# Two transformer layers on one core: the causal mask moved from TensorE to GpSimd, first and last slots rebuilt, inputs requested a slot ahead, the order of pieces set by slot

**Profile.** How to read it: one execution, slowest core, us unless ns; L and a number is a source line. 1 busy time by engine, 2 the same in 40 slices (tenths; PEclk the granted TensorE clock), 3 DMA queues, 4 the chain that set the end, 5 groups by cost and what they waited for, 6 DMA issues and landing times. The chain is left out here.

```text
span 1157.3 us, 18114 instructions
## 1 busy us (share of the span) xinstructions
PE 942.8 (81%) x6622; PEld 448.6 (39%) x6629; DVE 725.1 (63%) x2075; ACT 569.3 (49%) x833; POOL 166.3 (14%) x138
## 2 busy tenths in 40 slices
PE   3567878889888898888888869788888879798966
PEld 1122233333333343334444435344444444354444
DVE  3385566576665766657667466575758585766574
ACT  1466755646556555565644434354544536354411
POOL 1000011112111121011211112110101111111123
PEclk9798999999999999998999989998999999999989
DMA  5211211303113030130301302113040404031202
GB/s 198 71 42 33 74 74 33 124 14 106 38 32 124 10 121 27 33 124 1 138 20 48 109 1 71 68 32 107 5 135 1 138 1 138 2 95 36 65 1 73
DMA packets 51940, 74.22 MB, mean 64 GB/s; under 512 B 3312, under 2 KB 49200, under 8 KB 49392
## 3 DMA queue, kind: packets, MB, share of 16 engines
q1 hardware_dynamic: 51824, 72.75, 19.3%
HBM read 55.47 MB, written 17.27 MB: 63 GB/s over the span
## 5 line engine op out<-in xcount | busy, mean ns | idle before, releaser
L437 ACT ACTIVATE prob<-ps 128x1024 f32<-128x1024 f32 (+3 forms) x512 | 421.6, 863 | 241.2 <-PE ps L973 122.4
L987 PE MATMUL ps<-prob,vals 128*32 128x512 f32 (+3 forms) x2048 | 247.8, 557 | 18.7 <-ACT prob L437 7.4
L969 PE MATMUL ps<-q_st,k_st 32*128 32x512 f16 (+3 forms) x1024 | 145.8, 355 | 27.6 <-ACT prob L437 20.8
L827 DVE SCALAR_TENSOR_TENSOR work<-work,ps 128x512 f32<-128x512 f32 x136 | 93.4, 686 | 111.8 <-ACT work L492 111.1
L492 ACT ACTIVATE work<-ps 128x512 f32<-128x512 f32 x136 | 81.3, 598 | 152.5 <-PE ps L1095 151.9
L1115 PEld LDWEIGHTS ps<-down,work 128*128 128x128 f32 x1088 | 143.9, 196 | 25.9 <-issue 9.9
L1115 PE MATMUL ps<-down,work 128*128 128x128 f32 x1088 | 147.0, 281 | 1.0 <-POOL work L412 1.0
L412 POOL TENSOR_TENSOR work<-work 128x512 f32<-128x512 f32 x56 | 74.5, 1330 | 460.9 <-DVE work L833 460.9
L1093 PE MATMUL ps<-f_hi,up_hi 128*128 128x512 f16 x272 | 110.8, 407 | 29.4 <-DVE vals L606 8.6
L412 POOL TENSOR_TENSOR work<-work,gate_cols 128x512 f32<-128x512 f32 x56 | 74.2, 1326 | 399.7 <-DVE work L833 392.3
L1094 PE MATMUL ps<-f_lo,up_hi 128*128 128x512 f16 x272 | 109.1, 401 | 0.0
(11 more groups left out here) (174 smaller groups left out, 944.3 us busy)
## 6 DMA issues: line engine op xcount, KB each, us to landing
k_st<-k_rows SPq DMA_DIRECT2D x16, 512.0 KB, 4.1
q_st<-q_rows SPq DMA_DIRECT2D x16, 512.0 KB, 3.9
work<-g_rows SPq DMA_DIRECT2D x4, 2048.0 KB, 7.4
gate_cols<-g_rows SPq DMA_DIRECT2D x4, 2048.0 KB, 7.9
work<-g_rows SPq DMA_DIRECT2D x4, 1536.0 KB, 7.1
gate_cols<-g_rows SPq DMA_DIRECT2D x4, 1536.0 KB, 7.7
k_rows<-khi SPq DMA_DIRECT2D x32, 128.0 KB, 2.3
q_rows<-qhi SPq DMA_DIRECT2D x32, 128.0 KB, 3.0
```

What stands on the lines that cost most here:

```text
L437: A(prob[:, j % 3, 2 * half:2 * half + 2, q0:SEQ], ps[:, 2 * half:2 * half + 2, q0:SEQ], ACT.Exp, scale=SCORE_SCALE[layer]).then_inc(sems[ ...
L827: V.scalar_tensor_tensor(u[:, k % 2, :], th[:, k % 2, :], 1.0, ps[:, AB, :], ALU.add, ALU.mult).then_inc(a_read, 1)
L969: last = mm(ps[:, hh, q0:SEQ], k_st[head, own, g, kb * P:(kb + 1) * P], q_st[head, own, g, q0:SEQ], start=True, stop=not layer)
L987: last = mm(ps[32 * hh:32 * hh + 32, OB, q0:SEQ], vh, prob[:, j % 3, hh, q0:SEQ], start=kb == 0, stop=kb == NT - 1)
```

**Old kernel.**

- device time, median of 3 runs (us): 1158.83 (1158.04 to 1162.24)
- the profiled execution: its time / its span (us): 1159.41 / 1157.3
- busy in the span (us): TensorE, VectorE, ScalarE, GpSimd: 942.8, 725.1, 569.3, 166.3
- busy between 660 and 1010 us, rounds of the second layer (us): the same engines: 291.57, 233.49, 159.34, 50.03
- granted clock of TensorE between 660 and 1010 us: 0.94
- first and last copy of four heads' sums out of their bank, start (us): 56.4 and 1092.8

**Task.**

```python
# layer 0: attention with latent queries and keys, 8 routed experts (top 2) and 2 shared parts
x = x + L0_attn(layernorm(x))        # softmax over all 512 keys
x = x + L0_ffn(layernorm(x))         # y = sum_e gate_e * (silu(x w1) * (x w3)) w2, plus the shared ones
# layer 1: ternary weights, RMS-normed queries and keys, 6 routed experts (top 2) and 1 shared part
scores = jnp.einsum('bqhd,bkhd->bhqk', q, kr) * scale
causal = jnp.tril(jnp.ones((seqlen, seqlen), dtype=bool))
scores = jnp.where(causal[None, None], scores, -jnp.inf)
probs = jax.nn.softmax(scores, axis=-1)
y = jnp.einsum('bhqk,bkhd->bqhd', probs, vr)
x = x + L1_attn(layernorm(x))
x = x + L1_ffn(layernorm(x))
```

**Modification.**

- In the second layer the two mask matmuls per pair of heads go. After the exponentials of a round GpSimd sets the entries above the diagonal of four 128x128 blocks to zero (`affine_select`), and the values wait for that. The exponentials of such a round are one ScalarE instruction over four heads instead of two over two.
- The input of the next slot is requested in the middle of a slot instead of at its own start. At the program's start the input goes first and two packs of weights go on ScalarE's queue; TensorE runs 24 matmuls on constants; some projections of slot 0 use banks that are free then.
- The last sequence's experts follow within slot 17, each into a bank of its own, and VectorE multiplies them with the gates and adds them; for it the gates make no way through HBM.
- `PLAN` has other numbers, and slots 0, 1, 2, 8, 9, 10, 16, 17 have tables of their own (`SPECIAL`).

```diff
+WARM = 24
+PARTS = (2, 1)
...
+SPECIAL = {
+    0: {0: "a_stats a_norm a_turn a_latent a_rope_k a_key a_rope_q a_split_k a_query a_split_q a_value a_norms a_peak "
+           "a_flag a_shift"},
...
+    2 * BATCH + 1: {0: "x", 1: "f_out01 f_out23", 2: "f_turn f_rms f_project", 3: "x", 4: "x", 5: "f_stats", 6: "x", 7: "x",
+        8: "x", 9: "f_norm x", 10: "f_split", 11: "f_logits f_scores f_choose0 f_choose1 f_choose2 x_last",
+        12: "x+", 13: "x+ x+ x+", 14: "x+", 15: "x+", 16: "x+", 17: "x_last+"},
+    2 * BATCH + 2: {}}
...
+LAST_BANKS = (YB, 0, 1, 2, 3, OB, AB)
+SPARE = dict(a_key={AB: 0}, a_value={BB: 1}, a_rope_q={AB: 2, BB: 3}, a_query={AB: OB})
...
@@ SyncE @@
-                            if i:
-                                sp.wait_ge(sems["att_normed"], at("att_normed", i - 1))
-                                sp.wait_ge(sems["resid_kept"], at("resid_kept", i - 1))
-                            sp.dma_start(x_in[:], rows(i, "prepare", out if layer else t["x"]))\
-                                .then_inc(sems["x_loaded"], 16)
...
+                            if i + 1 < len(slots) and slots[i + 1]["prepare"] is not None:
+                                following = slots[i + 1]["prepare"]
+                                sp.wait_ge(sems["att_normed"], at("att_normed", i))
+                                sp.wait_ge(sems["resid_kept"], at("resid_kept", i))
...
+                                sp.dma_start(x_in[:], rows(i + 1, "prepare", out if following else t["x"]))\
+                                    .then_inc(sems["x_loaded"], 16)
@@ GpSimd @@
+                    def mask(i, j):
+                        kb = j % NT
+                        pool.wait_ge(sems["probs_made"], at("probs_made", i, j + 1))
+                        d = prob[:, j % 3, :, kb * P:(kb + 1) * P]
+
+                        nc.gpsimd.affine_select(out=d, in_=d, compare_op=ALU.is_ge, fill=0.0, base=0,
+                                                pattern=[[0, GH], [1, P]], channel_multiplier=-1)\
+                            .then_inc(sems["probs_masked"], 1)
...
+                            if now["rounds"] == 1 and half % 2 == 0:
+                                mask(n, half // 2)
@@ ScalarE @@
-                        A(prob[:, j % 3, 2 * half:2 * half + 2, q0:SEQ], ps[:, 2 * half:2 * half + 2, q0:SEQ], ACT.Exp,
+                        heads = GH // PARTS[layer]
+                        some = slice(half * heads, (half + 1) * heads)
+                        act.wait_ge(sems["scores_full"], at("scores_full", i, PARTS[layer] * j + half + 1))
+                        A(prob[:, j % 3, some, q0:SEQ], ps[:, some, q0:SEQ], ACT.Exp,
                           scale=SCORE_SCALE[layer]).then_inc(sems["probs_made"], 1)
@@ VectorE, the last sequence @@
+                    def add_gated(i, layer):
...
+                        for e in range(EXPERTS[layer]):
+                            k = SHARED[layer] + e
+                            dve.wait_ge(sems["down_full"], at("down_full", i, k + 1))
+                            settle()
+                            for b in range(NT):
+                                added = V.scalar_tensor_tensor(x_m[:, b, :], ps[:, LAST_BANKS[k], b * P:(b + 1) * P],
+                                                               gate[:, e, b:b + 1], x_m[:, b, :], ALU.mult, ALU.add)
@@ TensorE @@
-                            if layer:
-                                for hh in (2 * half, 2 * half + 1):
-                                    last = mm(ps[:, hh, q0:q0 + P], future[:], identb[:], start=False, stop=True)
...
-                        pe.wait_ge(sems["probs_made"], at("probs_made", i, 2 * j + 2))
+                        if layer:
+                            pe.wait_ge(sems["probs_masked"], at("probs_masked", i, j + 1))
+                        else:
+                            pe.wait_ge(sems["probs_made"], at("probs_made", i, PARTS[layer] * (j + 1)))
```

More of the change, by code:

```diff
@@ L71 @@
+        {1: "a_stats", 5: "a_norm", 8: "a_turn", 9: "a_qkv", 10: "a_square a_rms", 13: "a_rope", 18: "a_gain",
+         20: "a_transpose a_split_k", 21: "a_split_q", 31: "a_shift"}),
     gather=(
[L72 to L75, removed]
+        {0: "f_out01", 3: "f_out23", 5: "f_turn", 6: "f_project", 8: "f_stats", 10: "f_norm", 17: "f_split",
+         20: "f_logits", 21: "f_scores", 26: "f_choose0 f_choose1", 28: "f_choose2", 30: "f_gates"},
@@ new lines @@
+SPECIAL = {
+    0: {0: "a_stats a_norm a_turn a_latent a_rope_k a_key a_rope_q a_split_k a_query a_split_q a_value a_norms a_peak "
+           "a_flag a_shift"},
+    1: {0: "a_stats a_norm", 2: "w_split", 3: "a_turn", 5: "a_latent a_rope_k", 6: "a_key a_split_k",
+        7: "a_value a_rope_q a_query", 8: "a_split_q", 9: "w_ternary", 13: "a_norms", 19: "a_peak", 21: "a_flag",
+        27: "w_turn", 31: "a_shift"},
+    2: {0: "a_stats a_norm", 3: "f_out01", 5: "f_out23 f_turn", 6: "a_turn", 7: "a_latent", 8: "f_project",
+        9: "f_stats", 11: "a_rope_k a_key", 14: "f_norm", 15: "a_split_k a_value", 18: "a_rope_q", 20: "f_split",
+        24: "a_query a_split_q f_logits", 25: "a_norms", 26: "f_scores", 27: "f_choose0",
+        28: "a_peak f_choose1 f_choose2", 31: "a_flag a_shift f_gates"},
+    BATCH: {0: "f_out01 f_out23 f_turn", 1: "a_stats f_project", 2: "f_stats", 5: "f_norm", 9: "a_norm", 10: "f_split",
+        12: "f_logits", 13: "a_turn f_scores f_choose0", 14: "a_qkv", 16: "a_square", 17: "a_rms", 19: "a_rope",
+        22: "x x", 27: "a_gain a_transpose a_split_k f_choose1", 28: "a_split_q", 29: "x x x",
+        30: "x x x x x x_last", 31: "a_shift f_choose2 f_gates"},
+    BATCH + 1: {0: "a_stats f_out01 f_out23 f_turn", 1: "a_norm", 3: "f_project", 4: "f_stats f_norm", 6: "a_turn",
+        7: "a_qkv a_square", 9: "a_rms", 11: "f_split", 12: "f_logits f_scores", 13: "f_choose0 x", 15: "a_rope",
+        17: "f_choose1 x", 20: "f_choose2", 21: "a_gain", 25: "a_transpose", 26: "a_split_k", 27: "a_split_q x x",
+        28: "f_gates", 29: "x x x x x x", 31: "a_shift x_last"},
+    BATCH + 2: {0: "f_out01", 1: "x", 2: "x", 4: "x", 6: "f_out23", 7: "f_turn", 8: "f_rms", 10: "a_stats", 11: "a_norm",
+        13: "f_project", 14: "a_turn f_stats f_norm", 15: "a_qkv f_split", 16: "a_square", 17: "a_rms a_rope",
+        21: "f_logits", 23: "a_gain", 24: "f_scores x", 25: "a_transpose a_split_k a_split_q f_choose0 x x x",
+        26: "f_choose1 x", 27: "x x", 30: "x_last", 31: "a_shift f_choose2 f_gates"},
+    2 * BATCH: {0: "f_out01", 1: "f_out23", 4: "f_turn f_rms f_project", 10: "f_stats", 11: "f_norm", 13: "x",
+        15: "f_split", 17: "f_logits f_scores f_choose0", 18: "x", 21: "x", 23: "f_choose1", 24: "x", 25: "x",
+        26: "f_choose2 x", 28: "x", 31: "f_gates x_last"},
+    2 * BATCH + 1: {0: "x", 1: "f_out01 f_out23", 2: "f_turn f_rms f_project", 3: "x", 4: "x", 5: "f_stats", 6: "x", 7: "x",
+        8: "x", 9: "f_norm x", 10: "f_split", 11: "f_logits f_scores f_choose0 f_choose1 f_choose2 x_last",
+        12: "x+", 13: "x+ x+ x+", 14: "x+", 15: "x+", 16: "x+", 17: "x_last+"},
+    2 * BATCH + 2: {}}
@@ L202, in build @@
             weights=dict(weights_split=(1,), ternary_made=(1,), gain_flag_made=(1,)),
-            rounds=dict(scores_full=(32, 32), probs_made=(32, 32), values_added=(16, 16),
+            rounds=dict(scores_full=(PARTS[0] * ROUNDS, PARTS[1] * ROUNDS), probs_made=(PARTS[0] * ROUNDS, PARTS[1] * ROUNDS),
+                        probs_masked=(0, ROUNDS), values_added=(16, 16),
                         heads_copied=(4, 4)),
@@ L217, in build @@
         pads_made = ctx.enter_context(nc.semaphore("pads_made"))
+        ones_made = ctx.enter_context(nc.semaphore("ones_made"))
+        consts_made = ctx.enter_context(nc.semaphore("consts_made"))
+        vals_made = ctx.enter_context(nc.semaphore("vals_made"))
         pads_placed = ctx.enter_context(nc.semaphore("pads_placed"))
@@ L265, in tile, with pieces @@
             return buf[:, i * P:(i + 1) * P]
[L267 to L279, removed]
+        def pieces(numbers, slots):
+            plan, experts = [], [0] * len(numbers)
+            for n, slot in zip(numbers, slots):
+                halves = []
+                for half in range(2 * ROUNDS):
+                    names, now = [], []
+                    if n in SPECIAL:
+                        names = SPECIAL[n].get(half, "").split()
+                    else:
+                        for stage in ("weights", "prepare", "gather", "experts"):
+                            if slot[stage] is not None:
+                                names += PLAN[stage][slot[stage]].get(half, "").split()
+                    for name in names:
+                        i = numbers.index(n + name.count("+"))
+                        name = name.rstrip("+")
+                        now.append((i, name, experts[i] if name == "x" else 0))
+                        experts[i] += name == "x"
+                    halves.append(now)
```

(135 more changed lines are left out.)

74 lines of the change are left out of this document (31 added, 43 removed).

**Predicted.** TensorE was taken as the busiest engine in the second layer's rounds (291.6 of 350 us). Mask 40, start 10, requests and orders 10 sum to 60, rounded to 64 us saved: 1095 us, range 1062 to 1132.

**After the run.** Change in run time: -7.8%.

| | before | after |
|---|---|---|
| device time, median (us) | 1159.93 (4 runs, 1158.04 to 1162.24) | 1071.20 (4 runs, 1070.60 to 1072.45) |
| ratio after / before, 95% interval | | 0.9225 (0.9202 to 0.9248) |
| the profiled execution: its time / its span (us) | 1159.41 / 1157.3 | 1070.92 / 1068.9 |
| busy (us): TensorE, VectorE, ScalarE, GpSimd | 942.8, 725.1, 569.3, 166.3 | 871.0, 712.6, 557.1, 240.3 |

The forecast was 1095 us (1062 to 1132). The last copy of four heads' sums in each slot cuts the two traces into the same stretches; a slot's length here is the distance of two such copies.

What follows compares the result with a forecast made beforehand.

Steps and rivals of the forecast that it cites:

- slots that fit better: Whole kernel: the reason given for rounding the summed saving from 60 up to 64 us.
- The term of 10 us for requests and orders: Sixteen slots, layer changes included: earlier request of the later inputs and the new orders save 10 us.
- stay and will eat some of the gain: Second-layer rounds: TensorE's waits for VectorE remain, so 40 of the mask's 56 us are credited.
- The term of 40 us for the mask: Second-layer rounds: 256 pairs of mask matmuls at 0.22 us, 56 us, leave TensorE; 40 us credited.
- the low end of the bound: GpSimd: one 128x512 selection bounded by its copy (0.61 us) and its product (1.38 us) of that size.
- room on GpSimd: Second-layer slots: sixteen selections take 10 to 23 us of about 60 us, beside six products and a copy.
- the strongest way to slower: GpSimd: selections queue behind products waiting for VectorE, values hold TensorE 0.6 us in 128 rounds, 77 us; about 1172 us.
- sixteen products of 1.38 us: GpSimd, per slot: the upper bound for sixteen selections, given as 23 us.
- exponentials of 24 in a slot of about 60 us: Second-layer rounds: one-piece exponentials come to about 6 us a group, 24 a slot, called half of it.
- The start: Slot 0: the earlier input request is worth 5 us, spare banks and warm matmuls perhaps 5 more.
- the end: Last slot: experts need no gate transfer, but VectorE adds the gates after them; counted 0.

**Why the prediction came close, and which steps of it failed.**

The time fell from 1159.9 to 1071.2 us, 88.7 us, where 64 were forecast; it lies in the range. That the sum came near is luck: of its three terms the mask was put at 40 us and is worth about 17, and the orders with the requests were put at 10 us and gave more than 45. A further 4 us, for "slots that fit better", rested on no row.

The main cause is the new order of the pieces together with the earlier request of the input. In slots 3 to 7, where all stages are in the first layer and there is no mask, the span lost 45.9 us of 88.4. Mean length of one such slot:

| | old order | new order |
|---|---|---|
| input requested at the slot's start | 72.9 us (the kernel before) | 73.5 us |
| input requested a slot ahead | 72.7 us | 63.7 us (the change) |

Neither shortens these slots by itself. In the old order TensorE stood in front of pieces whose input VectorE had not finished: per slot 2.4 us for the router's normed input, 1.7 us for the values, 1.0 us for the bound on the norms. That is 5.1 of the 9.2 us per slot; smaller waits and 1.5 us less of TensorE's busy time make up the rest. The new order removes these waits, but it puts the statistics of the input first, and with the late request VectorE stood 8.1 us per slot waiting for the data; that kernel took 1175.5 us.

**The term of 10 us for requests and orders failed.** It rested on no row. The two together gave 45.9 us in slots 3 to 7 alone, and putting back only the second layer's old orders cost 36.6 us. The waits of TensorE for VectorE stood in the trace before, and in the first layer they were what a new order could remove; the forecast only said of the second layer that they "stay and will eat some of the gain".

**The term of 40 us for the mask failed.** The step was: 56 us of matmuls leave the busiest engine, GpSimd has room, credit 40. The price of the matmuls was not what was wrong: 32 pairs per slot at 0.22 us are 7.0 us, and TensorE's busy time fell by 9.0 us per slot. A selection takes 0.66 us, at the low end of the bound. But room on GpSimd as a share of time said nothing of its turn. With the mask moved and nothing else changed the kernel took 1181.9 us, 17.5 us more than before: the selections stood behind expert products which waited for VectorE, and TensorE waited 18.2 us for them in four slots. The forecast named this as the strongest way to slower, with 0.6 us in every round and a time of 1172 us; with the old orders it is what happens, as 18 waits of 1.0 us in the mean in 64 rounds. The new orders of the second layer put five of seven experts into the last third of the slot, and TensorE's waits for selections are 3.8 us in four slots, against 20.5 us with the old orders. Mean length of slots 11 to 15 with the early request:

| | old orders | new orders |
|---|---|---|
| mask on TensorE | 61.8 us | 59.7 us |
| selection on GpSimd | 65.2 us | 57.7 us |

In the changed kernel, putting the mask back on TensorE costs 17.2 us (1088.4 us; 13.0 to 25.2 us over its three runs). That is what the move is worth, less than half of the credit, and only with these orders. Of the 9.0 us per slot that TensorE was relieved of, 2.0 us shorten the slot: the engine then waits longer for VectorE, 3.5 instead of 0.3 us per slot for one operand of the router's matmuls (`f_lo`) alone. VectorE is as busy (43.3 of 57.7 us, TensorE 44.0).

Two figures beside the sum were loose: sixteen products of 1.38 us are 22 us and not 23, and exponentials of 24 in a slot of about 60 us are two fifths and not half. After the change they took about 5 us a group (1.88, 1.46, 1.03 and 0.60 us for the four widths), 20 us a slot.

**The start came near.** Ten us were forecast for slot 0; the first scores start 6.7 us earlier, and the rounds of slot 1 end 10.95 us earlier. **So did the end.** Zero was forecast, and the stretch after the last rounds is 0.6 us shorter. The parts of the start, those of the end, and the own tables of slots 8 to 10 (7.0 us less) were not tried one by one.

**What to carry to other kernels.**

Where every engine takes its pieces in one fixed order, count an engine's room by what stands in front of the new work, not by its busy share: a selection of 0.66 us cost up to 2 us of waiting, behind a product that had its own wait. Moving work off the busiest engine and reordering were one change here: in the second layer's old orders the move measured as a loss, and in the first layer the new order without the early request gained nothing. An early request is worth what the order does with it. Where two engines slow each other, the order also sets which of their instructions meet.

**What the runs showed of the hardware that was not expected.**

GpSimd's work lengthens some of VectorE's. In the changed kernel a VectorE instruction on 128x4 elements, 0.17 us elsewhere, took 1.26 us while a GpSimd product ran over the same stretch, and another took 0.55 us beside a selection:

```profile
859.60 0.64 POOL L434 TENSOR_SCALAR_AFFINE_SELECT prob<-prob 128x512 f32<-128x512 f32 x1
859.71 0.55 DVE L619 TENSOR_SCALAR rs<-rs 128x4 int32<-128x4 int32 x1
...
1029.08 1.27 POOL L458 TENSOR_TENSOR work<-work 128x512 f32<-128x512 f32 x1 [1.06 <-DVE work L895]
...
1029.11 1.26 DVE L620 TENSOR_SCALAR rs<-rs 128x4 int32<-128x4 int32 x1
```

It is not all of VectorE's work: `work<-work,ps` on 128x512, with one input in SBUF (the engines' working memory) and one in PSUM (the banks that TensorE writes), took its usual 0.69 us from 1027.53 us, beside the product that ran from 1026.74 to 1028.01 us.

With 80 selections VectorE was busy 216.3 us in slots 11 to 15, without them 204.7 us: 0.15 us per selection on average. The Trainium skill, page "SBUF — State Buffer", section "SBUF: two separate sides", says that a GpSimd instruction and a VectorE instruction in a two-port mode, or one with two inputs in SBUF against a GpSimd instruction that reads SBUF, take a shared pair of ports as an exclusive lock for a whole instruction, and that the other one blocks. The trace agrees: the VectorE instruction that began 0.03 us after the product ended 0.02 us after it (1030.37 and 1030.35 us), and the one with an input in PSUM was not held. Which mode the held instruction ran in, the trace does not tell.

The same thing stands in the first layer of the kernel before. In the slot from 294.59 to 366.85 us four VectorE instructions on 128x4 or 128x32 elements met a GpSimd product or addition and took 1.19 to 1.30 us each instead of 0.16 to 0.22; the first of them:

```profile
314.61 1.28 POOL L412 TENSOR_TENSOR work<-work 128x512 f32<-128x512 f32 x1 [0.91 <-DVE work L833]
314.65 1.27 DVE L558 TENSOR_SCALAR rs<-rs 128x4 int32<-128x4 int32 x1
```

In the changed kernel's slot from 266.71 to 330.45 us none of them is lengthened, and VectorE is busy 42.3 us instead of 46.3. Two of the four, 2.1 us longer together, lie on the way to the router's normed input, for which TensorE waited 2.4 us; that this wait comes from them was not tried by itself. The shorter busy time does not shorten the slot alone: with the late request VectorE is busy 42.4 us per slot as well, and a slot takes 73.5 us.
